# A graph network's gated layer: scores made in one go, the gate made on ScalarE

**Profiler page.** How to read it: one execution, slowest core, us unless ns; L and a number is a source line. 1 busy time by engine, 2 the same in 40 slices (tenths; PEclk the granted TensorE clock), 3 DMA queues, 4 the chain that set the end, 5 groups by cost and what they waited for, 6 DMA issues and landing times. The chain is left out here.

```text
span 4561.5 us, 52231 instructions
## 1 busy us (share of the span) xinstructions
PE 2508.0 (55%) x13165; PEld 2224.8 (49%) x13165; DVE 2092.7 (46%) x4633; ACT 1869.5 (41%) x4409; POOL 3316.7 (73%) x3337
## 2 busy tenths in 40 slices
PE   3444456666566665666566665666662333333343
PEld 2444456655455555655455554555552333323333
DVE  4222255555555555555555555555553334421111
ACT  2211246655565655566556554555551111110000
POOL 5777767777777767777677776777745777757776
PEclk7555567777677767777667776776765555555555
DMA  6333222222222212222222221222211222212222
GB/s 133 103 89 90 77 60 68 70 67 57 64 68 67 69 51 70 68 69 66 56 65 68 67 67 55 64 67 64 67 38 39 55 54 55 54 43 55 56 56 53
DMA packets 193758, 297.11 MB, mean 65 GB/s; under 512 B 81813, under 2 KB 116338, under 8 KB 193446
## 3 DMA queue, kind: packets, MB, share of 16 engines
q0 software_dynamic: 106496, 219.17, 18.6%
q10 hardware_dynamic: 33974, 57.75, 4.5%
q1 hardware_dynamic: 52976, 16.67, 1.5%
HBM read 272.08 MB, written 21.27 MB: 64 GB/s over the span
## 5 line engine op out<-in xcount | busy, mean ns | idle before, releaser
L605 POOL DMA_INDIRECT rows<-table,staged_src x3328 | 3315.7, 996 | 1235.2 <-issue 890.6
L776 PE MATMUL pD<-scatter,msg 128*128 128x80 f32 x4160 | 762.0, 359 | 690.1 <-PEq L774 690.1
L776 PEld LDWEIGHTS pD<-scatter,msg 128*128 128x128 f32 x4160 | 720.6, 269 | 764.7 <-issue 764.7
L697 PE MATMUL pD<-scatter,rows 128*128 128x80 f32 x2496 | 573.3, 424 | 757.3 <-PEq L689 432.5
L697 PEld LDWEIGHTS pD<-scatter,rows 128*128 128x128 f32 x2496 | 545.0, 330 | 785.7 <-issue 785.7
L768 PE MATMUL pC<-fw,hidden 128*128 (+1 forms) x4160 | 801.0, 367 | 198.7 <-PEq L766 196.8
L768 PEld LDWEIGHTS pC<-fw,hidden 128*128 128x128 f32 x4160 | 745.5, 275 | 235.4 <-issue 234.7
L959 ACT ACTIVATE scatter<-onehot,c_e 128x80 f32<-128x80 bf16 x2080 | 549.5, 346 | 482.0 <-ACTq L957 482.0
L1347 DVE TENSOR_TENSOR msg<-msg,rows 128x512 f32<-128x512 f32 x520 | 337.1, 689 | 625.0 <-DVEq L1140 619.8
L1136 DVE COPY staged_src<-src_i 128x8 int32<-128x8 int32 x416 | 74.4, 179 | 679.9 <-DVEq L1148 679.9
L942 ACT ACTIVATE hidden<-hidden 128x512 f32<-128x512 f32 x520 | 327.5, 630 | 62.2 <-ACTq L847 1.6
(11 more groups left out here) (195 smaller groups left out, 1593.3 us busy)
## 6 DMA issues: line engine op xcount, KB each, us to landing
rows<-table,staged_src POOLq DMA_INDIRECT x3328, 2.6
basis<-basis_d ACTq DMA_DIRECT2D x130, 256.0 KB, 2.8
table<-node_rows SPq DMA_DIRECT2D x66, 128.0 KB, 1.8
msg<-in_edge_weight_dram ACTq DMA_DIRECT2D x54, 128.0 KB, 3.1
basis_d<-basis ACTq DMA_DIRECT2D x26, 256.0 KB, 3.6
hidden<-in_edge_weight_dram ACTq DMA_DIRECT2D x48, 128.0 KB, 3.4
table<-node_rows SPq DMA_DIRECT2D x11, 132.0 KB, 2.2
out_dram<-node_rows SPq DMA_DIRECT2D x11, 128.0 KB, 1.8
```

The source lines that it names most:

```text
L605: pool.indirect_dma_start(out=rows[:, s, j, 0:width], out_offset=None, in_=tab[:, :], in_offset=bass.IndirectOffsetOnAxis(ap=staged_src[:, ...
L697: mm = pe.matmul(sum_ps, rows[:, g % RING, j, 0:D], scatter[:, g % 2, j, :], start=(j == 0), stop=(j == CH - 1))
L776: mm = pe.matmul(sum_ps, msg_of(g, h)[:, c * D:(c + 1) * D], scatter[:, g % 2, HALF * h + c, :], start=(h == 0 and c == 0), stop=(h == 1 a ...
```

**Old kernel.**

- median of 3 runs: 4556.85 us (4553.64 to 4558.97)
- the profiled execution: 4563.3 us, span 4561.5
- PE, PEld busy: 2508.0 us (55%), 2224.8 us (49%)
- VectorE, ScalarE busy: 2092.7 us (46%), 1869.5 us (41%)
- GpSimd busy: 3316.7 us (73%)
- TensorE's granted clock, whole span: 0.637

**Computes.**

```
x = x + (segment_sum(w * h[src], dst) @ W0.T + b0)
y = h;  five times:
    W = (ssp(rbf(w) @ fw1 + fb1) @ fw2 + fb2) * C(w)        # per edge
    agg = segment_sum((y @ lin1)[src] * W, dst) / degree
    y = layernorm(y + ssp(agg) @ lin2 + lin2_b) * ln_g + ln_b
x = x + y
alpha = tanh(h @ w_dst [dst] + h @ w_src [src] + gate_b)    # gated layer
x = x + segment_sum(h[src] * alpha * d[dst] * d[src] * w, dst)   # d = degree ** -0.5
x = x + (segment_sum(h[src], dst) @ W3.T + b3)
```

**Patch.** In phase 5 the destination score is no longer made by TensorE for each block. `gate_rows` makes it as a column, `dst_score` (a product with `gate_w[:, 0, :]` and a sum along the row, behind the table rows' own signal), and once the phase ends `node_scores` spreads all 25 columns over the partitions with products by the identity into seven PSUM banks, which ScalarE evicts into `score`. `gate_rows` of blocks 0 to 9 stands a turn later (`conv_due(g - 5)`), at the end of VectorE's turn; ScalarE's second centring stands in the iteration of M+4, behind the softplus logs.

In phase 6 ScalarE makes the gate chunk by chunk from `score` at the window's address, with the source score as bias of the tanh, and multiplies it by the edge weight, in 16 instructions a group; it now takes the relay's signal. VectorE multiplies the bare one-hot by that gate. In phase 0 the one-hot is weighted by ScalarE (`edge_scatter`). `gate_w` is loaded once, spread over the partitions, in place of a column and a row.

The diff, cut to its core:

```diff
...
         row_b = sb("row_b", [P, DEPTH, D])
-        gate_w = sb("gate_w", [P, 1])
-        w_src = sb("w_src", [P, D])
-        gate_wb = sb("gate_wb", [P, P])
+        gate_w = sb("gate_w", [P, 2, D])
+        dst_score = sb("dst_score", [P, TILES])
         gate_b = sb("gate_b", [P, 1])
...
+
+        score_parts = [(bank, range(4 * n, min(4 * n + 4, WHOLE))) for n, bank in enumerate(hid_ps + filt_ps)]
+        score_parts.append((node_ps_all, range(WHOLE, TILES)))
+        assert 4 * len(hid_ps + filt_ps) >= WHOLE
...
       load_weight(ln_bT[:, :], a["L1_gnn_ln_b"].rearrange("l d -> d l"), turned=True)
-      load_weight(gate_w[:, :], a["L2_gnn_gate_w"][:, 0:D].rearrange("a d -> d a"), turned=True)
-      load_weight(w_src[:, :], a["L2_gnn_gate_w"][0, D:2 * D].partition_broadcast(P))
+      load_weight(gate_w[:, :, :].rearrange("p s d -> p (s d)"), a["L2_gnn_gate_w"][0, :].partition_broadcast(P))
       load_weight(gate_b[:, :], a["L2_gnn_gate_b"].partition_broadcast(P))
...
   N_EDGE_LOADS = 3 + 9
-  N_LOADS = 4 + 4 + 4 + 4 + 5
+  N_LOADS = 4 + 4 + 4 + 4 + 4
...
-      def node_scores(b, to=node_ps):
-          pe.wait_ge(nT_full, 1)
-          pe.sem_inc(nT_full, -1)
-          pe.matmul(to[:, 0:size(b) * P], gate_wb[:, :], node_T[:, 0:size(b) * P], start=True, stop=True)\
-            .then_inc(score_ps, 1)
-          pe.wait_ge(score_taken, 1)
-          pe.sem_inc(score_taken, -1)
+      def node_scores():
+          pe.wait_ge(dots_full, 1)
+          pe.sem_inc(dots_full, -1)
+          for bank, ts in score_parts:
+              for k, t in enumerate(ts):
+                  mm = pe.matmul(bank[:, k * P:(k + 1) * P], dst_score[:, t:t + 1].broadcast_to([P, P]), ident[:, :],
+                                 start=True, stop=True)
+              mm.then_inc(score_ps, 1)
...
                       hidden_units(g // 2 + 1)
-                  if last:
-                      for b in conv_due(g - 5):
-                          node_turn(b, node_h[:, :, :], u_full)
-                          node_scores(b)
                   for b in conv_due(g - 2):
...
               else:
-                  node_turn(PRE, node_h[:, :, :], u_full, filt_ps[0])
-                  node_scores(PRE, filt_ps[1])
                   message_sums(g, 1)
                   node_lin2(END, l)
-                  for b in (MID, END):
-                      node_turn(b, node_h[:, :, :], u_full, filt_ps[0])
-                      node_scores(b, filt_ps[1])
...
-      def node_scores(b, ps=node_ps):
-
-          act.wait_ge(score_ps, 1)
-          act.sem_inc(score_ps, -1)
-          own(act.activation(score[:, block_nodes(b)], ps[:, 0:size(b) * P], ACT.Identity, bias=gate_b[:, 0:1]))
-          act.sem_inc(score_taken, 1)
-          act.sem_inc(score_full, 1)
+      def node_scores():
+          for bank, ts in score_parts:
+              act.wait_ge(score_ps, 1)
+              act.sem_inc(score_ps, -1)
+              own(act.activation(score[:, TILE_AT[ts[0]]:TILE_AT[ts[-1]] + P], bank[:, 0:len(ts) * P], ACT.Identity,
+                                 bias=gate_b[:, 0:1]))
...
+      def edge_scatter(g, weights):
+          act.wait_ge(onehot_full, 1)
+          act.sem_inc(onehot_full, -1)
+          for j in range(CH):
+              ins = act.activation(scatter[:, g % 2, j, :], onehot[:, g % 2, j, :], ACT.Copy,
+                                   scale=weights[:, g * CH + j:g * CH + j + 1])
+          ins.then_inc(scatter_full, 1)
+
+      def cutoff_weights(g):
+          edge_scatter(g, c_e)
+
...
                   load_widths(t)
+              edge_scatter(0, w_e)
+              edge_scatter(1, w_e)
               for g in range(GROUPS + 1):
...
                       node_turned(b)
+                  if g + 2 < GROUPS:
+                      edge_scatter(g + 2, w_e)
               for n in range(BASIS_RING):
...
                       for b in conv_due(g - 4):
-                          node_turned(b)
-                          node_scores(b)
+                          node_relu(b, node_h[:, :, :], x)
+                          node_guess(b)
                   for b in conv_due(g - 2):
                       node_guess(b)
-                      if last:
-                          node_relu(b, node_h[:, :, :], x)
-                          node_guess(b)
-                      else:
+                      if not last:
                           node_turned(b)
...
                       node_guess(b)
-                      if last:
-                          node_relu(b, node_h[:, :, :], x)
-                          node_guess(b)
-                      else:
+                      if not last:
                           node_turned(b)
+              if last:
+                  node_relu(PRE, node_h[:, :, :], x)
+                  node_guess(PRE)
               node_log_of(MID)
...
               else:
-                  node_turned(PRE, filt_ps[0])
-                  node_scores(PRE, filt_ps[1])
                   node_guess(MID)
...
                   node_guess(END)
-                  node_turned(MID, filt_ps[0])
-                  node_scores(MID, filt_ps[1])
                   node_relu(END, node_h[:, :, :], x)
                   node_guess(END)
-                  node_turned(END, filt_ps[0])
-                  node_scores(END, filt_ps[1])
           zero_sums()
...
       conv_edges(last=True)
+      node_scores()
+
+      def gate_weights(g, first, end):
+          if g > 1 and first == 0:
+              act.wait_ge(gate_free, 1)
+              act.sem_inc(gate_free, -1)
+          base = act.value_load(base_i[0:1, g:g + 1], min_val=0, max_val=NPAD)
+          for j in range(first, end):
+              ins = act.activation(gate[:, g % 2, j, :], score[:, bass.ds(base, WIN)], ACT.Tanh,
+                                   bias=rows[:, g % RING, j, D:D + 1])
+          own(ins)
+          for j in range(first, end):
+              ins = act.activation(gate[:, g % 2, j, :], gate[:, g % 2, j, :], ACT.Copy,
+                                   scale=w_e[:, g * CH + j:g * CH + j + 1])
+          ins.then_inc(gate_full, 1)
+
       with act.Fori(0, n_pass):
-          for g in range(GROUPS + 1):
-              if g < GROUPS:
-                  for part in (slice(0, CH),) if g < GROUPS - 1 else (slice(0, HALF), slice(HALF, CH)):
-                      act.wait_ge(gate_in, 1)
-                      act.sem_inc(gate_in, -1)
-                      act.activation(gate[:, g % 2, part, :], gate[:, g % 2, part, :], ACT.Tanh).then_inc(gate_full, 1)
-                      if part.start == 0:
-                          for b in done(g - 1):
-                              node_relu(b, node_h[:, :, :], x2)
-                              node_guess(b)
+          act.wait_ge(windows_set, 1)
+          act.sem_inc(windows_set, -1)
+          for g in range(GROUPS):
+              act.wait_ge(gathered[g % RING], 1)
+              act.sem_inc(gathered[g % RING], -1)
+              if g < GROUPS - 1:
+                  gate_weights(g, 0, CH)
               else:
-                  node_relu(END, node_h[:, :, :], x2)
-                  node_guess(END)
+                  gate_weights(g, 0, HALF)
+              for b in done(g - 1):
+                  node_relu(b, node_h[:, :, :], x2)
+                  node_guess(b)
+          act.wait_ge(gathered_last, 1)
+          act.sem_inc(gathered_last, -1)
+          gate_weights(GROUPS - 1, HALF, CH)
+          node_relu(END, node_h[:, :, :], x2)
+          node_guess(END)
       zero_sums()
...
           def build(g):
-              weighted(g, w_e).then_inc(scatter_full, 1)
+              match(onehot[:, g % 2, :, :], g).then_inc(onehot_full, 1)
...
           with dve.Fori(0, n_pass):
-              weighted(0, w_e)
-
-              def gate_halves(g, part, more_sums):
-                  base = window_start(g)
-                  n = part.stop - part.start
-                  dve.tensor_tensor(gate[:, g % 2, part, :],
-                                    score[:, bass.ds(base, WIN)].unsqueeze(1).broadcast_to([P, n, WIN]),
-                                    rows[:, g % RING, part, D:D + 1].broadcast_to([P, n, WIN]), ALU.add)\
-                     .then_inc(gate_in, 1)
-                  if more_sums and g > 0:
-                      add_sums(g - 1, rows_read=True)
-                      for b in done(g - 1):
-                          dve.sem_inc(agg_full, 1)
-                  if more_sums and g + 1 < GROUPS:
-                      own(weighted(g + 1, w_e))
+              dve.sem_inc(windows_set, 1)
+
+              def gated_sums(g, first, end):
                   dve.wait_ge(gate_full, 1)
                   dve.sem_inc(gate_full, -1)
-                  sub = scatter[:, g % 2, part, :]
-                  dve.tensor_tensor(sub, sub, gate[:, g % 2, part, :], ALU.mult).then_inc(scatter_full, 1)
+                  part = slice(first, end)
```

(73 more changed lines are left out.)

**Outcome.** The edit saved 1.0% of the run time.

The changed kernel takes **4509.56 us** (4507.14 to 4510.71, median of 4 runs) beside 4557.89 (4553.64 to 4558.97, 4 runs) of the kernel before on the same chip: ratio 0.9896, 95% interval 0.9883 to 0.9908, so 48 us or 1.0% faster. Forecast were 68 us and a time of 4489; 4509.56 lies inside the range, 21 us above that figure. The profiled execution took 4507.14 us, span 4505.3.

A forecast was written before the change was run, and what follows sets the result against it. GpSimd's row gathers, what lengthens them and the turnovers between phases were taken to bound the kernel. Terms summing to -68.3 us took the median from 4556.85 to 4488.6, given as 4489 us, range 4467 to 4526.

The forecast's parts named there:

- half of the backlog stays: Rival, 15%: phase 5's lengthened turns keep half the backlog, so its end gains only 14 us; 4511 us.
- gathers are held as often: Rival, 15%: in phases 0 and 6 product and match still fall on gather starts, gaining nothing there; 4517 us.
- step 5: Inside phase 6: fewer gathers held by VectorE's two-input operations, about 8 us left; -18 us, bounds -26 and +16.
- step 6: Phase 0: weighting moves from VectorE to ScalarE and no longer holds gathers; -10 us, bounds 0 and -12.
- Steps 1 and 2: Phase 5: long turn 10.1 us instead of 13.7, four turns at most 40 against the gathers' 42.4, lag about 7.
- no change: Rival, 4%: the backlog is VectorE's own and worse alignment in phase 6 gives back the rest; 4550 to 4566 us.
- Step 3: End of phase 5: turnover ahead of phase 6 40.8 us instead of 76.8; -36.0 us, bounds -42 and -14.
- Step 4: Destination scores made in one go, covered by GpSimd's ring of ten groups; 0 us, at most 12 without that cover.
- slower: Rival, 4%: ScalarE becomes the bound of phase 6 with 16 small instructions a turn; 4611 us.
- Step 7: Inside phase 5: phase 4's busy time and one more wide operation; -4 us, bounds +5 and -10.
- Step 8: End of phase 6: ScalarE's half gates take longer, VectorE loses two operations; +0.9 us, bounds 0 and +4.
- step 9: Start of the kernel: SP's column load of gate_w goes; -1.2 us, bounds 0 and -1.3.

The follow-up runs named there:

- relu_early: Changed kernel with ScalarE's second centring put back in front of the softplus logs, still no per-block turn and product; 4515.87 us, one execution.
- score_late: Kernel before with second centring and table rows late as in the change, TensorE's per-block turn and score product two turns later; 4516.04 us, one execution.
- gate_psum: Changed kernel with phase 6's weighted gate and the match's window numbers in PSUM instead of SBUF; 4490.64 us, ratio 0.9857.
- all_psum: Changed kernel with phase 6's gate, the match's window numbers in phases 0, 6 and 7, and the wide operations' small operands in PSUM; 4432.82 us.
- conv_only: Changed kernel with phases 0 and 6 put back, leaving only phase 5 and the scores at its end; 4510.85 us, ratio 0.9901.
- wide_conv: Changed kernel with phases 0 and 6 put back and the wide operations' small operands in PSUM; 4466.53 us, ratio 0.9800.
- wide_psum: Changed kernel with the small repeated operand of each wide VectorE operation at a phase's start copied into PSUM; 4455.11 us, ratio 0.9776.

**Why the prediction was right in the main, and where it was off.**

The time alone would not have told the forecast from two of its rivals: 4509.56 is 21 us from 4489, but 1 us from the 4511 of *half of the backlog stays* and 7 from the 4517 of *gathers are held as often*. The profile tells them apart. In the profiled executions, which are 56.2 us apart, step 5 fell short by 8.4 us and step 6 by 2.2, and phases 1 to 4 cost 4.5 that no term had.

- **Steps 1 and 2, the backlog: right.** Turns of 10.0 to 10.6 us, at the gathers' beat, a lag of 7, no wait at the softplus. The rival *half of the backlog stays* fell, and with it *no change*: relu_early and score_late show that even with one wait left in place hardly any backlog builds (turnovers of 43.0 and 38.2 us).
- **Step 3, the end of phase 5: right**, 39.84 for 40.8. The last two turns took 15.2 and 16.7 us for 15.6 and 17.0, but the lag ahead of them was 8.7 us and not 7.0: so lags of 13.8 and 20.4 us where 12.2 and 19.0 were summed, then 19.5 us for 21.8. That the total is within 1 us is in part luck, since these errors cancel.
- **Step 4, the scores: right**, nothing on the path, for the reason given.
- **Step 5, phase 6: the term that was mis-sized.** I had -18, with 8 us held; the profile shows -9.6, with 17.4 held. The mechanism was right, since gate_psum takes all of it away, but I placed product and match by one plain turn. In the one to three turns behind a block's work the product starts later, 0.67 to 1.20 us after a gather's start against 0.48 or less in nearly all others, and is still at work when the next gather starts. The 25.5 us of before were one turn's 0.49 times 52 as well; the trace counts 26.6 held, but 13.6 under line 1265 and 6.8 under line 1126, 40 gathers each, 5.1 under line 1278 and 1.1 under line 1130, so the total was met by luck. The rival *gathers are held as often* fell too, for phase 6 by 9.6 us, and so did *slower*: no turn of phase 6 waits for ScalarE long enough to delay a gather.
- **Step 6, phase 0: -7.8 for -10.** By the count of gathers that end 0.82 us after an operation, the weighting's holds go (18 gathers, 8.9 us), but the match, which I left where it is, holds 19 gathers for 5.0 us where it held 7 for 2.8. ScalarE now waits for a match ahead of its weighting (7.70 us at 152.73), its basis work and a block's centring come behind that, and VectorE waits 6.53 us for the block's deviation (162.03, line 1185). That this is what moves the match onto gathers is argued from one block. With the match's row in PSUM as well (all_psum) phase 0 falls to 395.4 us, near the floor.
- **Step 7, inside phase 5:** -3.6 for -4, the size right by luck. It was phase 4's busy time and one more wide operation. Against phase 4 of before, the match holds 8 gathers for 2.0 us and not 25 for 6.3, and the messages' product holds 10.2 us and not 6.8. **Step 8: +0.3 for +0.9; step 9: -0.7 for -1.2.**
- **What had no term, and should have:** phases 1 to 4. Their code is untouched, so I took them as fixed. They are 4.5 us busier than in the profiled execution of before and 10.7 busier than in conv_only, for the most part by gathers that the match holds. So of the -17.4 us of phases 0 and 6 next to nothing is left in the median (conv_only 4510.85, after 4509.56). What sets the conv phases' alignment stays open: no run turned it by hand, and wide_conv shows that it does not hang on the wide operations alone.

The rule weighed beforehand, by which steps 5 and 6 would have been nothing, fell with gate_psum. The rows show `tensor_tensor` operations holding gathers and, with one input in PSUM, not holding them. The Trainium skill, "SBUF — State Buffer", "Who interferes with whom", infers that `tensor_tensor` would not stall descriptor generation; the 18 us of phase 6 speak against that inference. The same section says that a VectorE instruction with at most one SBUF input, outside the two-port modes, does not contend with GpSimd; the traces bear that out, with gathers of 0.95 us under an operation of 3.49 us in wide_psum and of 0.94 us under those of 0.82 us in gate_psum.

**What to carry to other kernels.**

Where GpSimd's indirect gathers bound a kernel, count for each two-input VectorE operation how many of its inputs lie in SBUF, and put the small repeated one in PSUM: that was worth 77 us here (4509.56 to 4432.82), more than the whole change; the operations took no longer, and each copy 0.19 to 0.29 us. Before crediting a shorter engine with a gain, place its operations on the beat of the bounding one in the disturbed turns too, not in one plain turn; and give untouched phases a term of their own, of some microseconds, when their beat is a race. A backlog is a threshold: sum the turns over a period against the bounding engine's, since one wait less may be all it takes.

**What the runs showed that was not expected.**

- A gather that starts 0.07 us ahead of a wide operation was not held, one that starts 0.29 us after its start (phase 2 of the changed kernel, above) was held for all of it. conv_only's start of phase 2, where the next gather pays 2.2 us:

```profile
1151.12 0.94 POOL L608 DMA_INDIRECT rows<-table,staged_src  x1 [15.90 <-POOLq L606]
1151.19 3.49 DVE L1517 TENSOR_TENSOR y<-x,mv 128x3200 f32<-128x3200 f32 x1
1152.36 3.13 POOL L608 DMA_INDIRECT rows<-table,staged_src  x1 [0.30 <-issue]
```

- An operation with one input, in SBUF, held a gather as well, so counting inputs is not all. `deg<-deg`, the maximum of 3,280 columns with a constant, takes 2.06 us, less than the 3.49 that the two-input operations take for 3,200, and the gather that starts under it in all_psum takes 2.20 us and ends 0.81 us after it. Which one-input operations do this was not tried.

```profile
590.34 2.06 DVE L1529 TENSOR_SCALAR deg<-deg 128x3280 f32<-128x3280 f32 x1
591.01 2.20 POOL L611 DMA_INDIRECT rows<-table,staged_src  x1 [0.30 <-issue]
```

- The same code is busy 414.0 or 417.3 us in two phases of one execution, by where the match falls.
- With all edits together (all_psum) phases 6 and 7 are busy 392.5 us, under the 394.0 that the earlier trace rows gave as a floor: a gather nothing disturbs takes 0.943 us rather than 0.947. Phases 1 to 5 are still 406.7 to 410.6: the messages' product (both inputs in SBUF) and the match hold the rest, and that was not tried.
